# Layer norms of a graph-and-attention block: moments, mean and scale moved from VectorE to GpSimd, helper steps placed anew

## The diff under test

The four norms of block 2 get buffers and semaphores of their own. VectorE keeps only the eight bn_stats of a norm (batch 0's lng, done at the end of block 1, keeps the old way). GpSimd works out mean and variance from the statistics of the two half rows (moments), then applies mean and scale tile by tile and the gain (rescale), then the offset; for ln1 ScalarE's relu still applies them. The norm of lng is done in two halves, lng_norm0 and lng_norm1. In the batch before the last, ln2 and ln3 are no longer finished by VectorE but by GpSimd. The tables of helper steps are rewritten, and so are the lists of which steps use bank O, which low halves ScalarE evacuates, which high halves VectorE evacuates, and which masking units stand in pairs. The core of the diff:

```diff
-AUX1_LAST = {0: ([], ["pw0", "ln1_stats0"]), 1: (["ln1_stats1"], ["pw1"]), 2: (["ot0"], ["norm", "ln1_relu0"]),
+AUX1_LAST = {0: ([], ["pw0", "ln1_stats0"]), 1: (["ln1_stats1", "ln1_norm"], ["pw1"]), 2: (["ot0"], ["norm", "ln1_relu0"]),
...
 BESIDE = {
-    4: ([], ["h1t0"]), 5: ([], ["h1t1"]), 6: ([], ["g0", "g1", "rt0"]), 7: (["rt1"], []), 8: (["wo0"], []),
-    9: (["wo1"], []), 10: ([], ["ag0a", "ag0b", "ag0c"]), 11: (["ag0"], []), 13: ([], ["ag1a", "ag1b"]),
-    14: ([], ["ag1c", "x2t0"]), 15: (["ag1"], []), 16: (["x2t1"], ["w10"]), 17: ([], ["w11"]), 18: (["w12"], ["w13"]),
-    21: (["w20"], ["w21"]), 22: (["x1t0"], []), 23: (["x1t1", "q0"], []), 24: ([], ["v0"]), 25: (["q1"], ["v1"]),
-    26: (["k0", "k1"], []),
+    4: ([], ["h1t0"]), 5: ([], ["h1t1"]), 6: ([], ["g0", "g1", "rt0"]), 7: ([], ["rt1"]), 8: (["wo0"], ["wo1"]),
+    10: ([], ["ag0a", "ag0b"]), 11: ([], ["ag0c"]), 12: ([], ["ag0", "ag1a"]), 13: (["ag1b"], []),
+    14: (["ag1c"], ["ag1", "x2t0"]), 16: (["x2t1"], ["w10"]), 17: ([], ["w11"]), 18: (["w12"], ["w13"]),
+    21: (["w20"], ["w21"]), 22: (["x1t0"], ["x1t1", "q0"]), 24: (["q1"], ["v0"]), 25: ([], ["v1", "k0"]),
+    26: (["k1"], []),
 }
 ASIDE = {
-    0: ([], ["ln1_stats0"]), 1: ([], ["ln1_stats1", "x1b"]), 3: (["ln1_relu0"], ["ln1_relu1"]),
-    5: ([], ["h1t0", "rden"]), 6: (["h1t1"], ["g0", "rt0", "g1"]), 7: (["rt1", "gsplit"], []), 8: (["wo0"], []),
-    9: (["gmid"], []), 10: (["wo1", "ln2_stats0"], ["ln2_stats1"]), 11: (["ln2_apply0", "ag0", "ln2_apply1"], []),
-    14: ([], ["lng_stats0"]), 15: (["x2t0"], ["ag1"]), 16: (["x2t1"], ["lng_stats1", "w10"]),
-    17: ([], ["w11", "lng_apply0"]), 18: (["lng_apply1"], ["w12"]), 19: (["w13"], ["gelu"]),
-    20: (["lng_relu"], ["keep"]), 21: (["w20"], ["w21"]), 22: (["x1t0"], []), 23: (["x1t1", "q0"], ["ln3_stats0"]),
-    24: (["ln3_stats1"], ["v0"]), 25: (["q1", "v1"], ["qstack"]), 26: (["k0", "k1"], ["kstack"]),
-    27: ([], ["ln3_apply0", "ln3_apply1"]),
+    0: (["ln1_stats0"], []), 1: (["ln1_stats1"], []), 3: (["x1b"], []),
+    4: (["ln1_norm", "ln1_relu0", "ln1_relu1"], []), 5: (["rden"], ["h1t0", "h1t1"]), 6: ([], ["g0", "g1", "rt0"]),
+    7: (["gsplit"], ["rt1"]), 8: (["wo0"], []), 9: (["gmid"], []),
+    10: (["wo1", "ln2_stats0", "ln2_stats1"], ["ln2_norm"]), 12: ([], ["ag0"]),
+    15: (["lng_stats0", "x2t0", "lng_norm0", "ag1"], []), 16: (["x2t1", "lng_stats1", "lng_norm1"], ["w10"]),
+    17: ([], ["w11"]), 18: ([], ["w12"]), 19: ([], ["w13", "gelu"]), 20: ([], ["lng_relu", "keep"]),
+    21: (["w20"], ["w21"]), 22: (["x1t0"], []), 23: (["x1t1", "q0", "ln3_stats0"], ["ln3_stats1"]),
+    24: (["ln3_norm", "q1"], ["v0"]), 25: (["qstack"], ["k0"]), 26: (["v1", "k1"], ["kstack"]),
 }
 BESIDE_LAST = {
     4: (["rt0"], ["rt1"]), 6: ([], ["wo0"]), 7: (["wo1"], []),
 }
 ASIDE_LAST = {
     2: ([], ["x1b"]), 3: (["rden"], []), 4: (["rt0"], ["rt1"]), 6: ([], ["wo0"]), 7: (["wo1"], []),
-    9: (["ln2_stats0"], ["ln2_stats1"]), 11: (["ln2_apply0"], ["ln2_apply1"]), 13: (["x2t0"], ["x2t1"]),
+    9: (["ln2_stats0"], ["ln2_stats1"]), 10: (["ln2_norm"], []), 13: (["x2t0"], ["x2t1"]),
     14: ([], ["w10", "w11"]), 15: (["w12"], ["w13"]), 16: (["gelu"], []), 17: (["w20"], ["w21"]), 18: ([], ["ln3_stats0"]),
-    19: ([], ["ln3_stats1"]), 21: (["ln3_apply0"], []), 22: (["ln3_apply1"], []),
+    19: ([], ["ln3_stats1"]), 20: (["ln3_norm"], []),
 }
-ON_O = ('ag1', 'g1', 'h1t1', 'k1', 'v0', 'v1', 'w21', 'wo0', 'x1t1')
+ON_O = ('ag1', 'g1', 'h1t1', 'rt1', 'v0', 'v1', 'w11', 'w21', 'wo0', 'x1t1', 'x2t1')
 AV_AT = (10, 12)
-LO_BY_SCALAR = (7, 9, 10, 11, 13, 14, 19, 22, 23, 25, 26, 28, 29, 30, 31)
-HI_BY_VECTOR = (3, 12, 17, 23, 28, 29)
-PAIRED = (0, 6, 7, 10, 13)
+LO_BY_SCALAR = (0, 3, 4, 7, 14, 19, 22, 25, 26, 28, 29, 30, 31)
+HI_BY_VECTOR = (1, 3, 4, 10, 11, 12, 17, 18, 23, 28)
+PAIRED = (3, 7, 10, 12, 13)
...
-        def scale(c, n, k):
-
-            L = ln[c]
-            i = n * 2 + k
-            hold(L["mv_done"], i + 1)
-            if c == "next" and k == 1:
-
-                hold(h1_done, n * 2 + 2)
+        def scale_first(L):
+
+            hold(L["mv_done"], 1)
             nc.gpsimd.tensor_scalar(L["ve"][:, :], L["mv"][:, :, 1], 1.0, EPS, ALU.mult, ALU.add).then_inc(L["ve_done"], 1)
             nc.gpsimd.tensor_scalar(L["nm"][:, :], L["mv"][:, :, 0], -1.0, 0.0, ALU.mult, ALU.add).then_inc(L["ve_done"], 1)
-            hold(L["ve_done"], i * 2 + 2)
-            nc.gpsimd.tensor_tensor(L["rstd"][:, :], L["ve"][:, :], neg_half[:, :], ALU.pow).then_inc(L["rstd_done"], 1)
+            hold(L["ve_done"], 2)
+            nc.gpsimd.tensor_tensor(L["rstd"][:, :], L["ve"][:, :], neg_half[:, :], ALU.pow).then_inc(L["rstd_done"], 2)
+
+        def moments(c, i, tiles, stats_at):
+
+            L = ln[c]
+            S = L["stats"]
+            total, apart, spread, nm, ve = (L[k][:, tiles] for k in ("total", "apart", "spread", "nm", "ve"))
+            hold(L["stats_done"], stats_at)
+            nc.gpsimd.tensor_tensor(total, S[:, tiles, 1], S[:, tiles, 4], ALU.add)
+            nc.gpsimd.tensor_tensor(apart, S[:, tiles, 1], S[:, tiles, 4], ALU.subtract)
+            nc.gpsimd.tensor_tensor(spread, S[:, tiles, 2], S[:, tiles, 5], ALU.add).then_inc(L["step"], 1)
+            hold(L["step"], i * 4 + 1)
+            nc.gpsimd.tensor_scalar(nm, total, -0.5, 0.0, ALU.mult, ALU.add)
+            nc.gpsimd.tensor_scalar(spread, spread, 1.0 / D, EPS, ALU.mult, ALU.add)
+            nc.gpsimd.tensor_tensor(apart, apart, apart, ALU.mult).then_inc(L["step"], 1)
+            hold(L["step"], i * 4 + 2)
+            nc.gpsimd.tensor_scalar(apart, apart, 0.25, 0.0, ALU.mult, ALU.add).then_inc(L["step"], 1)
+            hold(L["step"], i * 4 + 3)
+            nc.gpsimd.tensor_tensor(ve, spread, apart, ALU.add).then_inc(L["step"], 1)
+            hold(L["step"], i * 4 + 4)
+
+        def rescale(c, i, k, rows_, tiles, gain):
+
+            L = ln[c]
+            nc.gpsimd.tensor_tensor(L["rstd"][:, tiles], L["ve"][:, tiles], neg_half[:, tiles], ALU.pow).then_inc(L["rstd_done"], 1)
+            hold(L["rstd_done"], i + 1)
+            for t in range(tiles.start, tiles.stop):
+                ins = nc.gpsimd.tensor_scalar(rows_[:, t, :], rows_[:, t, :], L["nm"][:, t:t + 1], L["rstd"][:, t:t + 1],
+                                              ALU.add, ALU.mult)
+            ins.then_inc(L["scaled"], 1)
+            hold(L["scaled"], k + 1)
+            part = rows_[:, tiles, :]
+            nc.gpsimd.tensor_tensor(part, part, rows_b(gain, tiles.stop - tiles.start), ALU.mult).then_inc(L["gained"], 1)
+            hold(L["gained"], k + 1)
 
         def pool_step(s, n, par):
-            if isinstance(n, int) and n == 0 and s == "lng_apply1":
-                return
-            if s == "ln1_stats1":
-                scale("next", n, 0)
-                L = ln["next"]
-                hold(L["rstd_done"], n * 2 + 1)
+            if n == 0 and s == "lng_stats1":
+                scale_first(ln["lng"])
+            if s == "ln1_norm":
+                L = ln["ln1"]
+                moments("ln1", n, slice(0, T), n + 1)
+                nc.gpsimd.tensor_tensor(L["rstd"][:, :], L["ve"][:, :], neg_half[:, :], ALU.pow).then_inc(L["rstd_done"], 1)
+                hold(L["rstd_done"], n + 1)
                 nc.gpsimd.tensor_tensor(L["nmr"][:, :], L["nm"][:, :], L["rstd"][:, :], ALU.mult).then_inc(nmr_done, 1)
             if s == "gsplit":
 
                 nc.gpsimd.tensor_tensor(parts[:, 2, :], rem, parts[:, 1, :], ALU.subtract).then_inc(glo_done, 1)
 
                 nc.gpsimd.tensor_tensor(gf, gf, rows_b("bc"), ALU.subtract).then_inc(gb_done, 1)
-            if s == "lng_stats1":
-                scale("next", n, 1)
-            if s == "lng_apply1":
-                hold(lng_applied, n * 1 + 1)
-                nc.gpsimd.tensor_tensor(gf, gf, rows_b("g1"), ALU.mult).then_inc(lng_affine, 1)
-                hold(lng_affine, n * 2 + 1)
-                nc.gpsimd.tensor_tensor(gf, gf, rows_b("be1"), ALU.add).then_inc(lng_affine, 1)
+            if s in ("lng_norm0", "lng_norm1"):
+                half = int(s[-1])
+                tiles = slice(HT * half, HT * (half + 1))
+                i = (n - 1) * 2 + half
+                moments("lng", i, tiles, 2 * n + half + 1)
+                rescale("lng", i + 2, i, gf, tiles, "g1")
+                nc.gpsimd.tensor_tensor(gf[:, tiles, :], gf[:, tiles, :], rows_b("be1", HT), ALU.add).then_inc(lng_affine, 1)
...
-        def statistics(c, n, k, src, half):
-
-            L = ln[c]
-            i = n * 2 + k
+        def statistics(c, src, half):
+
             for t in range(HT * half, HT * (half + 1)):
-                ins = nc.vector.bn_stats(L["stats"][:, t, :], src[:, t, :])
-            if half == 0:
-                return
-            if c == "next" and k == 1:
-
-                hold_dve(L["rstd_done"], i)
-            ins.then_inc(L["stats_done"], 1)
-            hold_dve(L["stats_done"], i + 1)
```

(86 more changed lines are left out.)

## The computation

```python
h = jnp.maximum(_layernorm(x, axis=-1), 0.0)                 # ln1
xp = jnp.einsum('mn,bnf->bmf', L_norm, h)
x1 = jax.nn.relu(_layernorm(xp @ Wc + bc, g1, be1)) + h      # lng
q, k, v = x1 @ Wq, x1 @ Wk, x1 @ Wv                          # 4 heads of 32
scores = jnp.where(adjacency > 0, q @ k.T / sqrt(hd), -1e9)
o = (jax.nn.softmax(scores, axis=-1) @ v) @ Wo + bo
x2 = _layernorm(x1 + o, g2, be2)                             # ln2
m = jax.nn.gelu(x2 @ W1 + b1, approximate=False) @ W2 + b2
x = x + _layernorm(x2 + m, g3, be3)                          # ln3
```

## Baseline

| what | value |
|---|---|
| time, median of 3 runs (lowest to highest) | 1251.21 us (1249.86 to 1252.37) |
| the profiled execution: its own time; its span | 1250.95 us; 1247.8 us |
| one steady batch of block 2 (same piece of the chain at 614.14 and 713.22 us) | 99.08 us |
| busy over 600 to 700 us: TensorE, VectorE, ScalarE, GpSimd | 96.55, 77.72, 77.18, 37.27 us |
| busy over the span: TensorE, VectorE, ScalarE, GpSimd | 91%, 72%, 64%, 33% |
| mean granted TensorE clock, share of full | 0.973 |

### One profiled run, no edit

One profiled execution on the slowest core, in us unless ns is written; L12 is line 12 of the kernel. 1 busy time (PEld: TensorE's weight loads), 2 busy tenths in 40 slices (PEclk: granted clock), 3 DMA queues, 4 the chain that ended last, 5 costly groups with the idle time before them and its releaser, 6 DMA issues.

```text
span 1247.8 us, 25629 instructions
## 1 busy us (share of the span) xinstructions
PE 1138.8 (91%) x10166; PEld 754.4 (60%) x10166; DVE 901.4 (72%) x2129; ACT 794.7 (64%) x1427; POOL 407.0 (33%) x412
## 2 busy tenths in 40 slices
PE   5699999999997698999999999999999999998875
PEld 3465665556664375576576676667667657655544
DVE  4876777677765357778777787787777877868575
ACT  3455554555441467858867867885886885876652
POOL 3433433334340022142443244233424334341101
PEclk9799999999999799999999999999999999999888
DMA  7001011101100200201200300400210120120000
GB/s 211 8 11 34 1 35 34 35 2 35 34 18 6 71 2 22 56 2 35 77 2 19 93 2 2 110 2 2 77 35 2 53 58 3 35 63 15 18 18 18
DMA packets 64214, 42.27 MB, mean 34 GB/s; under 512 B 2272, under 2 KB 61024, under 8 KB 64096
## 3 DMA queue, kind: packets, MB, share of 16 engines
q1 hardware_dynamic: 64096, 40.64, 11.8%
HBM read 21.76 MB, written 12.58 MB: 28 GB/s over the span
## 4 chain that ended last, share of the span: by engine, by line
PE 46%; DVE 12%; issue 3%; ACT 3%; POOL 2%; DMA 0%; SPq 0%; DVEq 0%; ACTq 0%; POOLq 0%
PE banks L1948 13%; PE banks L1937 9%; PE banks L1964 6%; PE banks L416 6%; DVE prob L1748 6%; PE banks L1921 2%; PE banks L444 2%; PE banks L408 2%; POOL rstd_next L271 2%; PE banks L401 1%; DVE stats_next L338 1%; DVE work L354 1%; ACT h1x L308 1%; PE banks L1905 1%; DVE pt L1757 1%
## 5 line engine op out<-in xcount | busy, mean ns | idle before, releaser
L1748 DVE CUSTOM_DVE_ANT_0 prob<-banks,off 128x1024 f32<-128x1024 f32 x256 | 307.6, 1217 | 132.2 <-PE banks L1937 131.2
L1584 ACT ACTIVATE prob<-prob,ntop 128x1024 f32<-128x1024 f32 x256 | 294.0, 1148 | 44.7 <-DVE ntop L1748 44.7
L1948 PEld LDWEIGHTS banks<-ident,prob 128*128 128x128 f32 x2048 | 228.2, 143 | 144.6 <-issue 99.1
L1948 PE MATMUL banks<-ident,prob 128*128 128x128 f32 x2048 | 279.7, 280 | 26.3 <-DVE pt L1757 16.5
L1937 PE MATMUL banks<-qk 32*128 32x512 f32 x512 | 148.1, 655 | 15.4 <-DVE ntop L1748 8.5
L1605 ACT ACTIVATE pt<-banks 128x512 f32<-128x512 f32 x208 | 123.8, 595 | 48.9 <-PE banks L1948 48.9
L1937 PE MATMUL banks<-kswap,qswap 32*128 32x512 f32 x512 | 148.1, 655 | 0.0
L1111 PE MATMUL banks<-hT 128*128 128x512 f32 x256 | 126.2, 617 | 5.2 <-ACT prob L804 3.7
L804 ACT ACTIVATE prob<-banks,nmax 128x1024 f32<-128x1024 f32 x64 | 71.2, 1112 | 89.1 <-DVE nmax L925 88.9
L1134 PE MATMUL banks<-pt,hrow 128*128 128x512 f32 x256 | 119.9, 593 | 0.7 <-DVE pt L934 0.7
L1964 PE MATMUL banks<-pt,vrow 128*32 128x256 f32 x1984 | 119.9, 382 | 0.0
(11 more groups left out here) (191 smaller groups left out, 1758.6 us busy)
## 6 DMA issues: line engine op xcount, KB each, us to landing
xin<-in_x SPq DMA_DIRECT2D x8, 512.0 KB, 5.1
pt<-in_adj SPq DMA_DIRECT2D x8, 512.0 KB, 10.3
after_block<-xn SPq DMA_DIRECT2D x8, 512.0 KB, 3.5
h1x<-after_block SPq DMA_DIRECT2D x8, 512.0 KB, 4.5
x_of_two_batches<-h1x SPq DMA_DIRECT2D x8, 512.0 KB, 3.2
qswap<-qk SPq DMA_DIRECT2D x16, 256.0 KB, 3.4
hid<-x_of_two_batches SPq DMA_DIRECT2D x7, 512.0 KB, 5.2
hid<-after_block SPq DMA_DIRECT2D x7, 512.0 KB, 4.0
```

The source lines that it names most:

```text
L1584: nc.scalar.activation(prob[:, u % SLOTS, :], prob[:, u % SLOTS, :], ACT.Exp, bias=ntop[:, u:u + 1], scale=-1.0, accum_out=den[:, par, u:u ...
L1748: nc.vector.tensor_tensor_reduce(prob[:, u % SLOTS, :], scores[u % 2], off[:, u // H, :], 1.0, 3.0e38, ALU.add, ALU.min, ntop[:, u:u + 1]) ...
L1948: ins = nc.tensor.transpose(banks[:, BANK_T + half, P * q:P * (q + 1)], prob[:, u % SLOTS, P * t:P * (t + 1)], ident[:, :])
```

## Measured

New time over old: 0.9954, so close to no change.

The changed kernel takes 1245.20 us (median of 6 runs, 1243.11 to 1246.61) against 1250.74 us before (6 runs, 1249.70 to 1252.37): ratio 0.9954, 95% interval 0.9941 to 0.9967. It is faster, by 5.5 us, where 25 us were forecast, and the time lies inside the range given.

A forecast was written before the change was run, and what follows sets the result against it. Steady batches were taken as bound by a chain mostly on TensorE that leaves it twice a batch. 27 us over six batches less some 2 us in the last gave 1251 - 25 = 1226 us, 8 in 10 between 1200 and 1247.

The forecast's parts named there:

- the waits for GpSimd's power: Steady batches: relu and scaling now come some slots behind their statistics, so these waits should leave the chain; no separate size.
- The feared overrun: GpSimd's norm 2 overruns its slots, TensorE waits about 4 us every batch, about 1275 us; slower given 0.12.
- 4 to 5 us a batch, 27 us in all: Six steady batches: estimated time coming back from the stretches off TensorE, most of them shared with masking and evacuation that stays.
- the 20.6 us a batch, in two stretches: Steady batch: chain off TensorE, 9.41 us around ln1's statistics, power and relu, 11.15 us around the graph layer's norm.
- about 2 us lost in the last batch: Last batch: some 2 us taken off the gain because norm 2 now runs on GpSimd.
- Moving work off VectorE: Aggregation and scaling leave VectorE; the scaling cost 32.8 and 29.9 us, about 9 us a batch.
- six evacuations going to VectorE: Six half evacuations a batch move from ScalarE to VectorE, set against the work taken off it; no time given.
- The scaling of one tile on GpSimd: Part of GpSimd's norm: eight small operations and eight scalings estimated at 0.2 to 0.3 us each.
- 12 us instead of 11: GpSimd's whole norm was estimated near 11 us; norm 2 has about four slots of 3.1 us for it.

## Looking back

### Why the prediction was right in direction and wrong in size

**Main cause.** The change gained 10.9 us in the steady part and lost 9.9 us in the last batch. It gained little because a steady batch is set by TensorE's own stream, of which the change takes nothing: with 64 short matmuls a batch left out, TensorE was busy for 3.32 us less and the batch fell by 3.32 us, from 97.04 to 93.72 us; with all of GpSimd's norm work left out it stayed at 97.04 us. It lost because in the last batch GpSimd's norms stand in program order ahead of work that TensorE needs: with ln2 and ln3 of that batch finished on VectorE again, the kernel took 1235.17 us instead of 1245.20 us.

**Right: the direction, and which waits leave the chain.** It was forecast that the waits for GpSimd's power would leave the chain of a steady batch. It no longer holds the power, the relu or the scaling, and of the statistics only 0.78 us; from 640 to 704 us it is all TensorE.

**Right: GpSimd's longer norms fit in the steady batches.** The feared overrun (TensorE waiting some 4 us at the transposes of x2 in each batch) didn't come: a batch is 97.04 us with GpSimd's norm work and without it.

**Wrong: 4 to 5 us a batch, 27 us in all.** This is the term that was mis-sized: a batch became 2.04 us shorter, and the six together 10.9 us. It was estimated as a share of the 20.6 us a batch, in two stretches, in which the chain ran over other engines. The prediction said that TensorE had matmuls in flight through most of them, but took no figure for it. A stretch of chain off TensorE is no idle time of TensorE: it was busy in 8.84 us of the first stretch of 9.41 us and in 10.22 us of the second of 11.15 us, so it had 1.5 us to win there and 3.45 us in the whole batch. The row of 96.55 us busy in 100 us was at hand and says the same. Of the 2.04 us, 0.90 us came out of TensorE's idle time (3.45 us a batch before, 2.55 us after). The other 1.14 us came out of its busy time, as the same 961 matmuls counted 95.63 us before and 94.49 us after; which waiting was hidden in it isn't shown. The Trainium skill, "Perfetto Trace Analysis", section "Identifying the Most-Contended Engine", warns that TensorE's matmul busy share doesn't tell how close a kernel is to its limit. The traces agree in so far as the same matmuls counted 1.14 us less. What told was the experiment that made the stream shorter.

**Wrong: about 2 us lost in the last batch.** It was 9.9 us. The prediction had priced ln2 there at some 2 us (TensorE waited 4.7 us for it instead of 0.6 us; putting it back gave 3.9 us). It put nothing for ln3, which ends in a store that nothing in the batch waits for. But ln3 with the residual's offset took GpSimd from 1164.15 to 1178.44 us, and the copy of the softmax reciprocals for the first final piece stands behind it. TensorE waited 12.4 us for that copy; with ln3 on VectorE again it waited 3.0 us, the last batch took 7.0 us less, and the kernel took 1239.03 us. Neither a lower clock nor the evacuation lists made this loss: TensorE was busy equally long in the last batch (97.47 us before, 97.65 us after), and with the old lists the last batch took 140.8 us instead of 141.6 us.

**Half right: what pays in the steady part.** Moving work off VectorE was named as the gain, and six evacuations going to VectorE as a cost against it. The runs show that norms, placing and lists give most of it only together: over the six batches the new placing and lists with the old norms gave 1.7 us, the new norms and placing with the old lists 3.9 us, and all of it 10.9 us. The new norms in the old places were not measured. The new evacuation lists were not a price of the change but carried much of its gain: with the old ones the relu of ln1 (3.09 us) stands in the chain on ScalarE, which is then busy for 78.3 of 100 us instead of 76.2 us.

**A figure that was too low.** The scaling of one tile on GpSimd was estimated at 0.2 to 0.3 us and takes 0.447 us. The norm ln2 in the last batch took from 1122.64 to 1134.60 us, 12 us instead of 11; that is not what decided.

### What to carry to other kernels

Before crediting a wait that leaves the chain, read the busy time of the bounding engine inside that very stretch: what it idles there says far more of what can come back than the length of the stretch, and a cut of a few microseconds in that engine's own stream shows whether it bounds. When work moves to a lightly loaded in-order engine, list what stands behind it on that engine in every stage, the last batch too; work whose result nobody waits for can still hold up the step after it. Here moving work between engines paid for the most part through the rebalancing that it allowed, so judge the move and the new balance together.

### What the runs showed of the hardware

Scaling a 128x128 tile with two operands per partition took 447 to 450 ns on GpSimd in all 168 cases, against a mean of 361 and 528 ns for the same shape on VectorE before, where the medians were 340 and 337 ns and the longest took 2401 ns. The long ones can be seen in the kernel before: four scalings that begin while GpSimd adds an offset take 3.15 us, the next four 1.11 us.

```profile
669.87 2.37 POOL L1504 TENSOR_TENSOR post<-post,v_b 128x1024 f32<-128x1024 f32 x1
```

```profile
669.93 3.15 DVE L354 TENSOR_SCALAR work<-work,nm_next,rstd_next 128x128 f32<-128x128 f32 x4 [0.61 <-POOL rstd_next L271]
...
674.15 1.11 DVE L354 TENSOR_SCALAR work<-work,nm_next,rstd_next 128x128 f32<-128x128 f32 x4
```

One of the four took 2385 ns, as long as GpSimd's addition, which ended at 672.24 us. The Trainium skill, "SBUF — State Buffer", section "Who interferes with whom", says that VectorE's tensor_scalar can run in a mode that needs the pair of ports shared with GpSimd, and that whoever comes second stands still until the other has finished. This trace agrees: GpSimd began at 669.87 us and VectorE at 669.93 us. With the scaling on GpSimd these holds are gone. The hold stood in the chain of the kernel before, with 1.94 us from 670.30 to 672.24 us; what it cost the batch isn't shown, as no run took it away alone. TensorE idled for 0.93 us of the 11.15 us around it.
